# Graph attention with a residual norm: reordered splits in the loop, and a last output in eight half rows

### What does this kernel compute?

```python
output = jnp.einsum('bni,io->bno', feature, weight)
q = jnp.einsum('bni,io->bno', feature, wq)
k = jnp.einsum('bni,io->bno', feature, wk)
alpha = jnp.einsum('bno,bmo->bnm', q, k)
alpha = jnp.maximum(alpha, 0.0) * (graph != 0).astype(alpha.dtype)
alpha = jax.nn.softmax(alpha, axis=1)
y = jnp.einsum('bnm,bmo->bno', alpha, output)
x = _layernorm(x + y, axis=-1)
```

### What was edited?

In the loop body ScalarE and VectorE keep the same operations in another order. VectorE splits blocks A22 and A21 of V(z) before the four parts of P(z), and the parts of P(a) earlier; ScalarE does the same on its side, with its splits of the next group's x and sums later. Behind the loop, the last output is filled in eight half rows, each in a bank of its own and counted by `half_filled`; VectorE adds each half as it comes. Rows 0 and 1 of pair 15 get their variance from ScalarE's squares, rows 2 and 3 from `bn_stats` and `bn_aggr` on VectorE; row 0 is centred and scaled by ScalarE. The mean of pair 14 is taken row by row inside the last group, its squares come earlier, and its rows are scaled by ScalarE as rstd times x plus shift. Pair 14 is stored in two halves. The new small tiles are `neg_mean_a`, `rstd_a`, `shift`, `half_sum`, `half_stats` and `row_stats`.

```diff
@@ -191,6 +199,19 @@
         added, mean_ready, squared = sem("added"), sem("mean_ready"), sem("squared")
         half_ready, var_ready, rstd_ready, normed = (
             sem("half_ready"), sem("var_ready"), sem("rstd_ready"), sem("normed"))
+        mean_a_ready, rstd_a_ready, shift_ready, scaled = (
+            sem("mean_a_ready"), sem("rstd_a_ready"), sem("shift_ready"), sem("scaled"))
+        half_added, half_measured, row_measured, centred = (
+            sem("half_added"), sem("half_measured"), sem("row_measured"), sem("centred"))
+        LAST_HALVES = [(A11, 0, 0), (A11, 1, 0), (A22, 2, 1), (A22, 3, 1),
+                       (A12, 0, 1), (A12, 1, 1), (A21, 2, 0), (A21, 3, 0)]
+        last_to = [o_bank[0][:, 0], o_bank[1][:, 0], o_bank[2][:, 1], bank_y[:, 0, 1],
+                   bank_z[:, 1], chain[:, 0, 1], chain[:, 1, 0], bank_y[:, 1, 0]]
...
@@ -279,12 +300,18 @@
             group(GROUPS - 1, more=False)
             sp.wait_ge(y_stored[1], 16 * (GROUPS - 1))
             load_xn(PAIRS - 1, 1)
-            store(PAIRS - 2, 0)
-            for r in range(R):
-                sp.wait_ge(normed, R * (PAIRS - 1) + r + 1)
+            for t in range(2):
+                sp.wait_ge(scaled, M * t + M)
+                sp.dma_start(out_rows[PAIRS - 2][:, M * t:M * t + M],
+                             xn[:, 0, M * t:M * t + M]).then_inc(y_stored[0], 16)
+            for k, r in enumerate((0, 1, 3, 2)):
+                if r == 0:
+                    sp.wait_ge(scaled, R + 1)
+                else:
+                    sp.wait_ge(normed, R * (PAIRS - 2) + k)
                 sp.dma_start(out_rows[PAIRS - 1][:, r], xn[:, 1, r]).then_inc(y_stored[1], 16)
-            sp.wait_ge(y_stored[0], 16 * GROUPS)
+            sp.wait_ge(y_stored[0], 16 * (GROUPS + 1))
             sp.wait_ge(y_stored[1], 16 * (GROUPS - 1 + R))
         @block.tensor
...
@@ -595,21 +622,18 @@
             def fill_last_o():
                 p = PAIRS - 1
-                to = [o_bank[0][:], o_bank[1][:], o_bank[2][:], bank_y[:, 0]]
                 pe.wait_ge(added, R * p)
-                for u in (A11, A22, A12, A21):
-                    g, j = u // 2, u % 2
-                    pe.wait_ge(p_lo_ready, R * p + M * g + M)
-                    pe.wait_ge(v_lo_ready, R * p + V_LAST[u])
-                    for n in range(M):
-                        rows = slice(n * P, (n + 1) * P)
-                        for m in range(M):
-                            t = g * M + m
-                            last = add_chunk(to[g * M + n][:, j], (p_hi[:, t, rows], p_lo[:, t, rows]),
-                                             (v_hi[:, t, j], v_lo[:, t, j]), m == 0, m == M - 1, True)
-                        if u in (A12, A21):
-                            last.then_inc(o_filled, 1)
+                for (u, r, j), to in zip(LAST_HALVES, last_to):
+                    g, rows = u // 2, slice(r % M * P, (r % M + 1) * P)
+                    if r % M == 0:
+                        pe.wait_ge(p_lo_ready, R * p + M * g + M)
+                        pe.wait_ge(v_lo_ready, R * p + V_LAST[u])
+                    for m in range(M):
+                        t = g * M + m
+                        last = add_chunk(to, (p_hi[:, t, rows], p_lo[:, t, rows]), (v_hi[:, t, j], v_lo[:, t, j]),
+                                         m == 0, m == M - 1)
+                    last.then_inc(half_filled, 1)
             def group(i):
                 fill_t(i)
...
@@ -749,33 +773,46 @@
             squares = c12_b[:].rearrange("q k n -> q (k n)")
-            def centred_squares(p, slot, r, by_tile=False):
-                if by_tile:
-                    act.wait_ge(mean_ready, p + 1 + r)
+            def centred_squares(p, slot, r, by_row=False):
+                if by_row:
+                    act.wait_ge(mean_ready, p + r)
                 elif r == 0:
                     act.wait_ge(mean_ready, p + 1)
                 act.wait_ge(squared, R * p + r)
                 nc.scalar.activation(squares, xn[:, slot, r], ACT.Square, bias=neg_mean[:, r:r + 1],
                                      accum_out=square_sum[:, r:r + 1]).then_inc(squared, 1)
+            def centred_squares_a(r):
+                act.wait_ge(mean_a_ready, r + 1)
+                act.wait_ge(squared, R * (PAIRS - 2) + r)
+                nc.scalar.activation(squares, xn[:, 0, r], ACT.Square, bias=neg_mean_a[:, r:r + 1],
+                                     accum_out=square_sum[:, r:r + 1]).then_inc(squared, 1)
+            def scale_a(r):
+                act.wait_ge(shift_ready, 1)
+                nc.scalar.activation(xn[:, 0, r], xn[:, 0, r], ACT.Identity, bias=shift[:, r:r + 1],
+                                     scale=rstd_a[:, r:r + 1]).then_inc(scaled, 1)
             def group(i, more=True):
                 a, b, z, y = 2 * i, 2 * i + 1, 2 * i - 1, 2 * i - 2
                 split_p(z, 0)
                 split_v(z, A22)
-                centred_squares(y, 0, 0)
+                split_s(i, 1, S2)
                 split_v(z, A21)
+                split_p(z, 1)
+                split_s(i, 1, S4)
                 copy_t(i, P1, 0)
-                split_s(i, 1, S2)
-                split_s(i, 1, S4)
                 copy_t(i, P1, 1)
                 split_s(i, 1, S1)
                 split_a(i, 1, A22)
-                split_p(z, 1)
                 split_p(z, 2)
+                split_p(z, 3)
+                centred_squares(y, 0, 0)
                 copy_t(i, P6, 0)
                 split_t_a(i, A11)
                 copy_t(i, P6, 1)
-                split_p(z, 3)
                 copy_t(i, P5, 0)
                 copy_t(i, P5, 1)
                 centred_squares(y, 0, 1)
...
@@ -799,30 +836,27 @@
                 exponent(a, 2)
                 copy_v(a, P6, 1)
                 exponent(a, 3)
+                split_p(a, 0)
                 copy_v(a, P5, 0)
                 copy_v(a, P5, 1)
-                split_p(a, 0)
-                if more:
-                    split_a(i + 1, 0, A21)
                 split_p(a, 1)
                 v_released(a)
                 split_v(a, A22)
+                split_p(a, 2)
+                split_v(a, A11)
+                split_p(a, 3)
                 if more:
+                    split_a(i + 1, 0, A21)
                     split_s(i + 1, 0, S2)
+                split_v(a, A12)
+                if more:
                     split_s(i + 1, 0, S3)
                     split_s(i + 1, 0, S1)
-                split_v(a, A11)
-                split_v(a, A12)
-                if more:
                     split_a(i + 1, 0, A11)
-                split_p(a, 2)
+                split_v(a, A21)
                 if more:
                     split_a(i + 1, 0, A12)
                     split_s(i + 1, 0, S4)
-                split_v(a, A21)
-                split_p(a, 3)
-                if more:
                     split_a(i + 1, 0, A22)
                 act.wait_ge(t_lo_ready, 8 * i + 4 + T_LO[1][A12])
...
@@ -850,27 +884,39 @@
                 p = PAIRS - 1
                 for r in range(R):
                     exponent(p, r)
+                act.wait_ge(var_ready, p - 1)
+                centred_squares_a(0)
+                centred_squares_a(1)
                 copy_v(p, P1, 0)
+                split_p(p, 0)
                 copy_v(p, P1, 1)
-                split_p(p, 0)
+                split_p(p, 1)
+                centred_squares_a(2)
                 copy_v(p, P6, 0)
-                split_p(p, 1)
+                split_p(p, 2)
                 copy_v(p, P6, 1)
-                split_p(p, 2)
+                centred_squares_a(3)
                 copy_v(p, P5, 0)
                 split_p(p, 3)
                 copy_v(p, P5, 1)
-                centred_squares(p - 1, 0, 0)
                 v_released(p)
                 split_v(p, A22)
-                centred_squares(p - 1, 0, 1)
+                scale_a(0)
                 split_v(p, A11)
                 split_v(p, A12)
-                centred_squares(p - 1, 0, 2)
+                scale_a(1)
+                scale_a(2)
                 split_v(p, A21)
-                centred_squares(p - 1, 0, 3)
-                for r in range(R):
-                    centred_squares(p, 1, r, by_tile=True)
+                scale_a(3)
+                for r in range(M):
+                    centred_squares(p, 1, r, by_row=True)
+                act.wait_ge(squared, R * p + 1)
+                nc.scalar.activation(xn[:, 1, 0], xn[:, 1, 0], ACT.Identity, bias=neg_mean[:, 0:1]).then_inc(centred, 1)
+                act.wait_ge(rstd_ready, p)
+                act.wait_ge(centred, 1)
+                nc.scalar.activation(xn[:, 1, 0], xn[:, 1, 0], ACT.Copy, scale=rstd[:, 0:1]).then_inc(scaled, 1)
             def split_first_v(r):
                 act.wait_ge(v0_filled, r + 1)
...
@@ -1082,17 +1128,23 @@
                 nc.vector.tensor_scalar(xn[:, slot, r], xn[:, slot, r], neg_mean[:, r:r + 1], rstd[:, r:r + 1],
```

(134 more changed lines are left out.)

### What does the profiler show before the change?

One profiled execution on the slowest core, in us unless ns is written; L12 is line 12 of the kernel. 1 busy time (PEld: TensorE's weight loads), 2 busy tenths in 40 slices (PEclk: granted clock), 3 DMA queues, 4 the chain that ended last, 5 costly groups with the idle time before them and its releaser, 6 DMA issues.

```text
span 536.9 us, 9927 instructions
## 1 busy us (share of the span) xinstructions
PE 515.9 (96%) x3259; PEld 466.1 (87%) x3259; DVE 386.4 (72%) x741; ACT 321.1 (60%) x745; POOL 267.2 (50%) x198
## 2 busy tenths in 40 slices
PE   8999999999999999999999999999999999999993
PEld 6889997898979988799978989789897998879993
DVE  4767745779568786588857796577956978656676
ACT  5666565385853856648554676538585385664663
POOL 0397964358525567148551495435852565710002
PEclk9999999999999999999999999999999999999998
DMA  7405231053600625025240344205260062302344
GB/s 268 163 0 197 83 132 43 21 155 120 235 20 20 215 85 208 20 81 185 105 175 20 117 155 160 95 20 183 90 234 20 23 211 104 150 1 74 122 156 156
DMA packets 30719, 62.05 MB, mean 116 GB/s; under 512 B 2032, under 2 KB 3056, under 8 KB 30704
## 3 DMA queue, kind: packets, MB, share of 16 engines
q1 hardware_dynamic: 30704, 61.87, 33.3%
HBM read 45.09 MB, written 16.78 MB: 115 GB/s over the span
## 4 chain that ended last, share of the span: by engine, by line
PE 84%; DVE 9%; issue 3%; ACT 2%; DMA 1%; POOL 0%; DVEq 0%; POOLq 0%; SPq 0%; ACTq 0%
PE o_bank L293 11%; PE o_bank L295 11%; PE o_bank L294 11%; PE chain L293 10%; PE chain L295 9%; PE chain L294 9%; PE bank_y L293 5%; PE bank_y L294 5%; PE bank_y L295 5%; DVE p_lo L1052 3%; DVE v_lo L979 3%; PE bank_z L293 2%; PE bank_z L295 2%; PE bank_z L294 2%; DVE parts L991 1%
## 5 line engine op out<-in xcount | busy, mean ns | idle before, releaser
L1349 POOL TENSOR_TENSOR s_lo<-xs,s_hi 128x512 fp32r<-128x512 f32 x60 | 87.7, 1480 | 49.4 <-ACT s_hi L668 49.0
L1344 POOL TENSOR_TENSOR a_lo<-xt,a_hi 128x512 fp32r<-128x512 f32 x42 | 59.9, 1434 | 46.1 <-ACT a_hi L660 46.1
L1354 POOL TENSOR_TENSOR rstd<-var_eps,minus_half 128x4 f32<-128x4 f32 x15 | 15.3, 1018 | 117.1 <-DVE var_eps L1076 117.1
L295 PE MATMUL o_bank<-t_hi,a_lo 128*128 128x256 f32 x256 | 72.4, 283 | 0.0
L294 PE MATMUL o_bank<-t_lo,a_hi 128*128 128x256 f32 x256 | 72.4, 283 | 0.0
L293 PE MATMUL o_bank<-t_hi,a_hi 128*128 128x256 f32 x256 | 72.4, 283 | 0.0
L1052 DVE SCALAR_TENSOR_TENSOR p_lo<-soft,inv_sum,p_hi 128x256 fp32r<-128x256 f32 x64 | 55.2, 881 | 17.8 <-ACT p_hi L747 17.8
L1340 POOL TENSOR_TENSOR xs<-xt 128x512 f32<-128x512 f32 x30 | 39.6, 1336 | 41.8 <-DMA xt<-in_x_t 23.9
L687 ACT COPY parts<-chain 128x256 f32<-128x256 f32 x90 | 33.3, 371 | 42.6 <-PE chain L295 41.5
L677 ACT COPY parts<-chain 128x512 f32<-128x512 f32 x42 | 24.7, 587 | 47.1 <-DVE v_lo L979 32.0
L293 PE MATMUL o_bank<-v_hi,p_hi 128*128 128x512 f32 (+1 forms) x132 | 50.7, 384 | 1.4 <-DVE soft L1035 1.4
(11 more groups left out here) (191 smaller groups left out, 1599.0 us busy)
## 6 DMA issues: line engine op xcount, KB each, us to landing
xt<-in_x_t SPq DMA_DIRECT2D x64, 256.0 KB, 3.4
xn<-in_x SPq DMA_DIRECT2D x16, 1024.0 KB, 5.3
out<-xn SPq DMA_DIRECT2D x15, 1024.0 KB, 4.3
adj<-in_adj_t SPq DMA_DIRECT2D x16, 512.0 KB, 6.0
xn<-in_w SPq DMA_DIRECT2D x4, 256.0 KB, 4.6
xn<-in_wq_t SPq DMA_DIRECT2D x4, 256.0 KB, 6.0
parts<-in_wk_t SPq DMA_DIRECT2D x4, 256.0 KB, 6.1
out<-xn SPq DMA_DIRECT2D x4, 256.0 KB, 2.0
```

What stands on the lines that cost most here:

```text
L295: return nc.tensor.matmul(dst, a[1], b[0], start=False, stop=last, skip_group_check=shared)
L1344: nc.gpsimd.tensor_tensor(a_lo[:, slot, u], xt[:, u], a_hi[:, slot, u].bitcast(F32), ALU.subtract).then_inc(a_lo_ready[slot], 1)
L1349: nc.gpsimd.tensor_tensor(s_lo[:, slot, s], xs[:, s], s_hi[:, slot, s].bitcast(F32), ALU.subtract).then_inc(s_lo_ready[slot], 1)
```

### How fast was the old version?

| | value |
|---|---|
| time, median of 3 runs | 539.57 us (539.29 to 541.98) |
| profiled execution, its own time | 538.71 us |
| its span in the profile | 536.9 us |
| TensorE matmuls busy | 515.9 us (96%) |
| VectorE busy | 386.4 us (72%) |
| ScalarE busy | 321.1 us (60%) |
| GpSimd busy | 267.2 us (50%) |
| last matmul ends at | 528.3 us |
| last scaling by VectorE ends at | 534.45 us |

### Did it help?

New time over old: 0.970, so faster.

The changed kernel takes 523.97 us (523.82 to 524.30, 4 runs), where the kernel before took 539.43 us beside it (538.47 to 541.98). The ratio is 0.970, with a 95% interval of 0.967 to 0.973. The span of the profiled execution fell from 536.9 to 522.0 us.

What follows compares the result with a forecast made beforehand. TensorE was taken to bound the seven groups, working in 96% of the span. Savings of 10.3 + 1.5 + 2.7 = 14.5 us gave 525 us, forecast as 526 us for lost slack, range 522 to 533.

Steps and rivals of the forecast that it cites:

- the masks: Second half of each group: `p_lo` of rows 2 and 3 ahead of the masks saves up to 2.8 us, 1.5 counted.
- the tail: Behind the last matmul: the last scalings end at 531.8 where they ended at 534.45, 2.7 us less.
- The 1 us that was added to the forecast: Whole kernel: the sum gave 525 us, and 526 us was forecast since later engines lose slack.
- The wait for `chain`: Seven groups: TensorE's wait for ScalarE's copy of `chain` goes, 8.6 us plus 1.7 us for long first products, 10.3 us.
- The risk named (540 us): Each group: later ScalarE splits, bunched GpSimd work slowing VectorE; new waits of 1.5 us or more give back 10.3 us.

### Why was the prediction right on the sum, and wrong on two of its terms?

The time was forecast as 526 us within 522 to 533, and 523.97 us was measured. The sum had three terms and came to 14.5 us; 15.5 us were gained. Most of that, 10 to 11 us, comes from one thing: VectorE now makes two `v_lo` (low parts of blocks of V) before it waits for TensorE's `bank_z`, and TensorE no longer stands still for a copy that hung on them.

Two terms missed in opposite directions, the masks by about 1.5 us too little and the tail by 1.3 us too much. That their errors cancelled, so that the sum came within 1 us, is luck. The 1 us that was added to the forecast because later engines lose slack came from no row, and nothing of it was seen.

**The wait for `chain` (10.3 us expected, 11.0 measured, 9.9 by the spans).** This is the main cause, and the prediction named it: TensorE's wait for ScalarE's copy out of the PSUM block `chain` would go. Before, VectorE made the `v_lo` of block A21 behind its wait for `bank_z` and behind three `p_lo`; ScalarE's copy may not write over the block in `parts` until that `v_lo` is made (in the group read, the copy started at 470.77, as soon as the `v_lo` was made), and TensorE may not write over `chain` until the copy is made. So TensorE stood still for 1.2 us in each of 7 groups, and its first product after that took 0.47 us, not 0.23. With only VectorE's two `v_lo` moved ahead of its sum, in the kernel before, the time fell from 539.63 to 528.62 us. With only that order put back in the changed kernel it rose from 523.97 to 533.44 us. The size came out as the wait and the long product behind it were both counted, from the rows of the trace. ScalarE's new order of the first half cannot do it alone, as the second of these runs shows, and is not needed for it, as the first shows.

The prediction put the `v_lo` into VectorE's idle stretch and ahead of the `p_lo`, and did not say how much hangs on the first of the two. It must run before the sum for A11, with which the idle stretch ends, and not only before the `p_lo`. With the `v_lo` of A21 alone moved ahead of the `p_lo` but behind the sum, the kernel before took 531.99 us (6.9 us less), 3.4 us more than with both ahead of the sum, since two slow `v_lo` (2.90 us together) then made the second sum late, and through it a later copy: a wait of 0.5 us was left for TensorE's weight loads in each of 7 groups.

**The masks (1.5 us expected, about 3 measured).** This term was for TensorE's 6 waits for VectorE's mask of a score bank. The mechanism was as told: with four `p_lo` ahead of the masks, the mask that frees a score bank comes before TensorE wants the bank. In one group of the kernel before it started at 445.59 us, right behind a `v_lo`; in the same group of the changed kernel it starts at 432.04 us, after VectorE has idled 0.42 us for TensorE's scores, so it is as early as it can be. These are the rows of VectorE and of TensorE's product behind it before, and of VectorE after:

```profile
445.59 0.68 DVE L1035 SCALAR_TENSOR_TENSOR soft<-adj,o_bank 128x512 f32<-128x512 int32 x1
446.41 0.47 PE L293 MATMUL o_bank<-v_hi,p_hi 128*128 128x512 f32 x1 [0.23 <-DVE soft L1035]
```

```profile
432.04 0.69 DVE L1081 SCALAR_TENSOR_TENSOR soft<-adj,o_bank 128x512 f32<-128x512 int32 x1 [0.42 <-PE o_bank L322]
```

The term was mis-sized by discounting what its waits cost (2.8 us by the rows before) to 1.5 with no row that called for it. With ScalarE's and VectorE's order of the second half of the group put back in the changed kernel, the 6 waits are back, the time is 527.54 us (3.6 us more) and the span 3.1 us longer.

**The tail (2.7 us expected, 1.4 measured).** This term was read off the end of VectorE's last scaling, 2.7 us nearer to the last matmul than before. The step that failed is that the end would follow the last scaling by as much as before. The scaling came out nearly where it was put: 3.8 us behind the last matmul, against 3.5 forecast and 6.1 before. But the kernel before finished the four rows of pair 15 1.0 to 1.3 us apart, longer than the 0.65 us that the 256 KB of a row need at the 400 GB/s measured below (an estimate), so these stores did not meet. Its DMA queue:

```profile
531.21 3.60 SPq L285 DMA_DIRECT2D out<-xn  x4
```

Now the four rows are finished between 517.4 and 518.7 us. Rows 0 and 1 wait for one root of GpSimd and rows 2 and 3 for the next, 0.8 us later; all four stores go into the queue within 1.8 us, and the DMA engines, idle until 518, are full at 402 and 416 GB/s from 519 to 521 us (stretches of 1 us at the end of the changed kernel):

```profile
517.00:518.00 1.00, 0.00 (x0) 0.00 (x0) 0.74 (x2) 0.60 (x1) 0.67 (x1) 0.62 0.00 0
518.00:519.00 1.00, 0.00 (x0) 0.00 (x0) 0.71 (x2) 0.00 (x0) 0.00 (x0) 0.50 0.54 209
519.00:520.00 1.00, 0.00 (x0) 0.00 (x0) 0.00 (x0) 0.00 (x0) 0.00 (x0) 0.50 1.05 402
520.00:521.00 1.00, 0.00 (x0) 0.00 (x0) 0.00 (x0) 0.00 (x0) 0.00 (x0) 0.50 1.07 416
521.00:522.00 1.00, 0.00 (x0) 0.00 (x0) 0.00 (x0) 0.00 (x0) 0.00 (x0) 0.50 0.07 23
```

After the stretch stand its length, the busy us of TensorE, its weight loads, VectorE, ScalarE and GpSimd, then the granted clock, the DMA engines' busy share, and GB/s. With only the last row stored, in a single run, the time from the last scaling to the end went back from 3.3 to 2.5 us: its store was issued 0.1 us after the row was ready and landed 2.0 us later, where the last of the four was issued after 0.3 us and took 2.6. The whole tail alone, with the loop as before, gave 537.48 against 538.86 us.

**The risk named (540 us) did not come.** It was that GpSimd's work, bunched by ScalarE's later splits, would slow VectorE and make new waits. GpSimd's own busy time fell from 267.2 to 258.1 us, and VectorE's from 386.4 to 368.1 us. VectorE does wait more for GpSimd's root before its scalings (10.1 us over 7 times, against 4.9 over 8), but TensorE waits for none of it.

The pieces close within the noise: by the medians 11.0 us for VectorE's `v_lo` in the kernel before, 3.6 for the second half and 1.4 for the tail make 16.0, where 15.5 was measured; by the spans 9.9, 3.1 and 1.5 make 14.5 of 14.9. What ScalarE's order of the first half adds to this was not run by itself; the sum leaves nothing clear for it.

### What carries over to other kernels?

When an engine off the bottleneck idles for a result and then does a row of small tasks, look which of those tasks the bottleneck waits for through two or three others, and put it ahead of the engine's own wait, not only ahead of its neighbours: here that made the difference between 531.99 and 528.62 us. Count the long first instruction after each gap along with the gap. In a tail, finishing all rows together moves part of the cost to the stores, so an estimate must end with the bytes that are still to be moved after the last result, not with the last result.

### What did the runs show of the hardware that was not expected?

VectorE's operations have no fixed price beside GpSimd, and a new order changes it. `p_lo` has the same shape and count in both kernels, and its mean fell from 881 to 543 ns, which is 21 us less of VectorE's busy time. The listing by shape for VectorE, of the kernel before and then of the changed one:

```profile
L1052 DVE SCALAR_TENSOR_TENSOR p_lo<-soft,inv_sum,p_hi 128x256 fp32r<-128x256 f32 x64 | 55.2, 881 | 17.8 <-ACT p_hi L747 17.8
L979 DVE TENSOR_TENSOR v_lo<-parts,v_hi 128x512 fp32r<-128x512 f32 x45 | 50.2, 1116 | 1.3 <-ACT v_hi L731 0.9
```

```profile
L1098 DVE SCALAR_TENSOR_TENSOR p_lo<-soft,inv_sum,p_hi 128x256 fp32r<-128x256 f32 x64 | 34.0, 543 | 6.3 <-ACT p_hi L771 6.1
L1025 DVE TENSOR_TENSOR v_lo<-parts,v_hi 128x512 fp32r<-128x512 f32 x45 | 47.6, 1071 | 0.9 <-ACT v_hi L755 0.9
L1025 DVE TENSOR_TENSOR v_lo<-chain,v_hi 128x512 fp32r<-128x512 f32 x17 | 11.6, 689 | 7.2 <-ACT v_hi L755 7.2
```

The `v_lo` that reads `chain` in PSUM takes 689 ns on average, and the one of the same size that reads `parts` in SBUF 1071 ns. The Trainium skill (GPSIMD Engine Reference, Specifications) says that GpSimd shares its SBUF interfaces with VectorE and contends with VectorE's instructions that have two SBUF inputs; these rows agree. The traces show it operation by operation. Of the 64 `p_lo` in the kernel before, 25 ran with no sum or difference of GpSimd beside them, at 0.47 to 0.49 us each, and 39 ran beside one, at 1.14 us on average; in the changed kernel it was 44, and 20 at 0.69 us. Of the 17 `v_lo` that read `chain`, 15 ran beside GpSimd and took 0.69 us on average, no more than the two that ran alone. No run changed GpSimd's work by itself. The main gain does not hang on this: with only VectorE's two `v_lo` moved in the kernel before, `p_lo` still took 827 ns on average, and the time fell by 11.0 us.
